# Graph layer on one core: the receivers of the edges are loaded first, and other setup work moves behind the count

## The diff under test

The receivers have a semaphore of their own (`dst_in`) and are loaded first, as soon as their area is prepared; the loads of the senders wait for theirs, and only the edge features wait for the clearing of `attr`, which GpSimd does last. The row `fill` is loaded behind the edge loads. ScalarE no longer waits for the angle before it issues the table fill. The one-hot ring has eight tiles instead of four, and the loops around it do eight tiles a turn. Of `xr` only the four extra columns are cleared. Clearing `stat2`, the angle of the cosine, the float copies of the receivers and the cosine itself come behind the one-hot loop.

```diff
-        hot_p = la(4, P, dt=BF16)
-        hot_c = la(4, COLS, dt=BF16)
+        hot_p = la(8, P, dt=BF16)
+        hot_c = la(8, COLS, dt=BF16)
...
-            sp.dma_start(fill, a["L0_gnn_b_comb"].rearrange("(o n) -> o n", o=1).to_broadcast([P, C])).then_inc(fill_in, 16)
-            sp.wait_ge(pool_init, 4)
             n_full = FULL_LANES * NT
-            for k, name in enumerate(("dst", "src")):
-                sp.dma_start(ends[0:FULL_LANES, k], a[name][0:n_full].rearrange("(p t) -> p t", t=NT)).then_inc(edges_in, 16)
-                sp.dma_start(ends[FULL_LANES:FULL_LANES + 1, k, 0:LAST_LANE], a[name][n_full:E].rearrange("(p t) -> p t", p=1)).then_inc(edges_in, 16)
+            for k, (name, landed) in enumerate((("dst", dst_in), ("src", edges_in))):
+                sp.wait_ge(pool_init, 1 + 2 * k)
+                sp.dma_start(ends[0:FULL_LANES, k], a[name][0:n_full].rearrange("(p t) -> p t", t=NT)).then_inc(landed, 16)
+                sp.dma_start(ends[FULL_LANES:FULL_LANES + 1, k, 0:LAST_LANE], a[name][n_full:E].rearrange("(p t) -> p t", p=1)).then_inc(landed, 16)
...
+            sp.dma_start(fill, a["L0_gnn_b_comb"].rearrange("(o n) -> o n", o=1).to_broadcast([P, C])).then_inc(fill_in, 16)
             load(st_qkv, a["L0_mix_w_qkv"].rearrange("(k p) n -> p k n", p=P))
...
             part112 = FULL_LANES // 16 * 16
+            sp.wait_ge(pool_init, 4)
             load(attr[0:part112], a["edge_attr_64"][0:part112 * NT, :].rearrange("(p t) c -> p t c", t=NT))
...
             g.iota(ends[:, 1], pattern=[[0, NT]], base=0, channel_multiplier=0).then_inc(pool_init, 1)
-            g.memset(attr, 0.0).then_inc(pool_init, 1)
...
+            g.memset(attr, 0.0).then_inc(pool_init, 1)
             pool.wait_ge(weights_in, 16 * N_WEIGHTS)
...
             sc.preload_act_table(ACT.Sin)
-            act.wait_ge(angle_ready, 1)
-            sc.activation(cut2, cut2, ACT.Sin).then_inc(cos_ready, 1)
             act.wait_ge(fill_in, 16)
             act.dma_start(agg_tab.rearrange("(p r) c -> p r c", p=P), fill.unsqueeze(1).to_broadcast([P, TABLE // P, C])).then_inc(table_filled, 16)
-
-            sc.preload_act_table_set("natural_log_exp_and_others")
             act.wait_ge(weights_in, 16 * N_WEIGHTS)
...
             ins.then_inc(halves_ready, 1)
+            act.wait_ge(angle_ready, 1)
+            sc.activation(cut2, cut2, ACT.Sin).then_inc(cos_ready, 1)
+            sc.preload_act_table_set("natural_log_exp_and_others")
             act.wait_ge(slots_ready, 1)
...
-            v.memset(xr, 1.0)
+            v.memset(xr[:, :, :, C:C + 4], 1.0)
             v.memset(rms[:], 0.0)
-            v.memset(stat2[:], 0.0)
             chain(v.memset(dot2[:], 0.0))
             dve.wait_ge(constants_ready, 3)
-            dve.wait_ge(edges_in, 96)
+            dve.wait_ge(dst_in, 32)
+
+            v.tensor_scalar(ei[:, 0], ends[:, 0], 2, 127, ALU.logical_shift_right, ALU.bitwise_and)
...
+            v.tensor_copy(dst_p, ei[:, 0])
+            chain(v.tensor_copy(dst_c, ei[:, 1]))
...
-            PEEL_E = 4 + NT % 4
-            for t in range(PEEL_E):
-                hot(t, t % 4, t - 3)
-            with dve.Fori(0, (NT - PEEL_E) // 4) as i:
-                for k in range(4):
-                    hot(i * 4 + (PEEL_E + k), (PEEL_E + k) % 4, i * 4 + (PEEL_E + k - 3))
+            PEEL_E = 8 + NT % 8
+            for t in range(PEEL_E):
+                hot(t, t % 8, t - 7)
+            with dve.Fori(0, (NT - PEEL_E) // 8) as i:
+                for k in range(8):
+                    hot(i * 8 + (PEEL_E + k), (PEEL_E + k) % 8, i * 8 + (PEEL_E + k - 7))
+            v.memset(stat2[:], 0.0)
+            dve.wait_ge(edges_in, 64)
             chain(v.tensor_scalar(cut2, cut, -1.0, None, ALU.mult))
...
```

More of the change, by code:

```diff
@@ L340, in graph_layer @@
         edges_in = sem("edges_in")
+        dst_in = sem("dst_in")
         table_filled = sem("table_filled")
@@ L949, in _, with hot @@
             v.memset(acc, 0.0)
-            v.memset(xr, 1.0)
+            v.memset(xr[:, :, :, C:C + 4], 1.0)
             v.memset(rms[:], 0.0)
-            v.memset(stat2[:], 0.0)
             chain(v.memset(dot2[:], 0.0))
             dve.wait_ge(constants_ready, 3)
-            dve.wait_ge(edges_in, 96)
+            dve.wait_ge(dst_in, 32)
+            v.tensor_scalar(ei[:, 0], ends[:, 0], 2, 127, ALU.logical_shift_right, ALU.bitwise_and)
+            v.tensor_scalar(ei[:, 1], ends[:, 0], 9, 2, ALU.logical_shift_right, ALU.logical_shift_left)
+            chain(v.tensor_scalar(ei[:, 2], ends[:, 0], 3, None, ALU.bitwise_and))
+            chain(v.tensor_tensor(ei[:, 1], ei[:, 1], ei[:, 2], ALU.bitwise_or))
+            v.tensor_copy(dst_p, ei[:, 0])
+            chain(v.tensor_copy(dst_c, ei[:, 1]))
+            def hot(t, k, used):
+                wait(dve, hot_used, used)
+                v.tensor_scalar(hot_p[:, k], iota_h[:, 0:P], dst_p[:, bass.ds(t, 1)], None, ALU.is_equal)
+                v.tensor_scalar(hot_c[:, k], iota_h[:, 0:COLS], dst_c[:, bass.ds(t, 1)], None, ALU.is_equal).then_inc(hot_ready, 1)
+            PEEL_E = 8 + NT % 8
[6 more added lines that the diff above has]
+            dve.wait_ge(edges_in, 64)
             chain(v.tensor_scalar(cut2, cut, -1.0, None, ALU.mult))
@@ L960, in _ @@
             v.tensor_scalar(cut2, cut2, float(np.pi) / 2, None, ALU.add).then_inc(angle_ready, 1)
[L961 to L964, removed]
             v.tensor_copy(dst_f, ends[:, 0])
-            v.tensor_copy(dst_p, ei[:, 0])
-            chain(v.tensor_copy(dst_c, ei[:, 1]))
             v.tensor_copy(ident_b[:], ident[:])
-            chain(v.tensor_scalar(ei[:, 0], ends[:, 0], 0xFF00, None, ALU.bitwise_and))
+            v.tensor_scalar(ei[:, 0], ends[:, 0], 0xFF00, None, ALU.bitwise_and)
             chain(v.tensor_scalar(ei[:, 1], ends[:, 0], 0xFF, None, ALU.bitwise_and))
@@ L1467, in count_tile @@
                 ins.then_inc(counted if last else hot_used, 1)
-            PEEL_E = 4 + NT % 4
+            PEEL_E = 8 + NT % 8
             for t in range(PEEL_E):
[L1471 to L1476, removed]
+                count_tile(t % 8, t + 1, t == 0, False)
+            with pe.Fori(0, (NT - PEEL_E) // 8 - 1) as i:
+                for k in range(8):
+                    count_tile((PEEL_E + k) % 8, i * 8 + (PEEL_E + k + 1), False, False)
+            for t in range(NT - 8, NT):
+                count_tile(t % 8, t + 1, False, t == NT - 1)
             rank_totals(rk[:, 0], 1)
```

## What the kernel has to compute

```python
cut = 0.5 * (jnp.cos(edge_weight * jnp.pi / CUTOFF) + 1.0)
cut = cut * (edge_weight < CUTOFF).astype(jnp.float32)
W = (edge_feats @ W_dist + b_dist) * cut[:, None]
x_j = embed_table[node_z][senders]
msgs = x_j * W
agg = jax.ops.segment_sum(msgs, receivers, num_segments=node_feats.shape[0])
out = jnp.concatenate([node_feats, agg], axis=1) @ W_comb + b_comb
```

## Where the time went without the edit

| what | value |
|---|---|
| time, median of 3 runs | 2880.81 us (2880.16 to 2883.67) |
| the profiled execution's own time | 2879.14 us |
| its span in the profile | 2877.4 us |
| busy share of the span: TensorE, VectorE, ScalarE, GpSimd | 89%, 78%, 53%, 64% |
| VectorE clears tiles (the tile `xr` alone: 3.52 us) | 0.92 to 8.73 us |
| GpSimd clears `attr` | 1.38 to 6.69 us |
| the six edge loads are issued | 6.72 to 13.76 us |
| the row `fill` is issued, and takes to land | 0.82 us, 3.1 us |
| the first one-hot tile starts | 20.10 us |
| VectorE reads the counts | 72.80 us |
| VectorE starts the statistics of x | 80.68 us |
| granted TensorE clock, 20 to 60 us and 60 to 120 us | 1.00, then 0.53 to 0.55 |

### One profiled run, no edit

The page is one execution under the profiler, slowest core; times in us unless marked ns, Lnnn a source line. Parts: engine busy times, 40 slices in busy tenths (PEclk is TensorE's granted clock), DMA queues, the critical chain, the costliest instruction groups (busy, mean ns, idle before and its releaser), DMA issues.

```text
span 2877.4 us, 71388 instructions
## 1 busy us (share of the span) xinstructions
PE 2569.7 (89%) x18109; PEld 1934.9 (67%) x18109; DVE 2258.5 (78%) x7475; ACT 1535.9 (53%) x4099; POOL 1848.6 (64%) x1496
## 2 busy tenths in 40 slices
PE   5499999999969999999999923699999999999997
PEld 1377777777758888888888812366666666666665
DVE  7488888888759999999999977566767667676673
ACT  0277777777727888888888840222323233232331
POOL 1266666666668888888888810465566665666663
PEclk9699999999989999999999955799999999999999
DMA  8866666666579999999999911233232222323221
GB/s 268 86 194 188 191 189 192 191 193 190 160 168 236 249 244 246 243 243 246 246 247 243 239 41 16 56 78 71 73 79 75 73 76 71 79 75 76 74 72 47
DMA packets 336450, 433.32 MB, mean 151 GB/s; under 512 B 179629, under 2 KB 257774, under 8 KB 336254
## 3 DMA queue, kind: packets, MB, share of 16 engines
q1 hardware_dynamic: 204382, 290.33, 33.4%
q0 software_dynamic: 106624, 128.86, 23.2%
q10 hardware_dynamic: 25376, 13.31, 2.5%
HBM read 251.42 MB, written 155.23 MB: 141 GB/s over the span
## 4 chain that ended last, share of the span: by engine, by line
PE 56%; DVE 20%; issue 12%; ACT 6%; DMA 3%; DVEq 2%; POOL 0%; SPq 0%; ACTq 0%; POOLq 0%
PE bank L1445 51%; DVE area L1206 5%; ACT area L844 3%; PE bank L1503 3%; DVE area L1185 3%; DVE area L1195 2%; DVE area L1260 2%; PE bank L1487 2%; DMA area<-area 2%; DMA slot_tab<-area 1%; DVE area L1289 1%; ACT area L752 1%; DVE area L1173 1%; DVEq L469 1%; DVEq L470 1%
## 5 line engine op out<-in xcount | busy, mean ns | idle before, releaser
L658 POOL DMA_INDIRECT area<-agg_tab,area x392 | 626.2, 1597 | 120.7 <-issue 90.0
L869 ACT ACTIVATE area<-bank,b_c 128x512 f32<-128x512 f32 x392 | 269.5, 688 | 721.0 <-PE bank L1445 721.0
L1445 PE MATMUL bank<-area,w_s 128*128 128x512 bf16 x2352 | 519.8, 381 | 38.6 <-DMA area<-area 36.8
L1445 PE MATMUL bank<-w_s,area 128*128 128x256 bf16 x4704 | 521.4, 273 | 0.0
L1445 PEld LDWEIGHTS bank<-w_s,area 128*128 128x128 bf16 x4704 | 460.3, 98 | 63.5
L689 POOL DMA_INDIRECT area<-layer_out,area x196 | 206.6, 1054 | 397.8 <-issue 225.8
L1445 PEld LDWEIGHTS bank<-area,w_s 128*128 128x128 bf16 x2352 | 227.6, 98 | 320.0 <-issue 44.4
L1445 PE MATMUL bank<-area 128*128 128x257 f32 (+5 forms) x1693 | 293.6, 346 | 61.0 <-DVE area L978 28.9
L1445 PEld LDWEIGHTS bank<-area 128*128 128x128 f32 (+4 forms) x1693 | 218.6, 168 | 119.7 <-DVE area L978 41.3
L1445 PE MATMUL bank<-wc_s,area 128*128 128x256 bf16 (+1 forms) x2352 | 276.2, 275 | 16.4 <-DVE area L1185 16.4
L1393 DVE TENSOR_TENSOR area<-area 128x512 bf16<-128x512 f32 x392 | 271.4, 692 | 13.4
(11 more groups left out here) (299 smaller groups left out, 5059.9 us busy)
## 6 DMA issues: line engine op xcount, KB each, us to landing
area<-in_x SPq DMA_DIRECT2D x194, 512.0 KB, 4.4
xs_tab<-area SPq DMA_DIRECT2D x98, 512.0 KB, 3.3
area<-xs_tab SPq DMA_DIRECT2D x98, 512.0 KB, 6.7
layer_out<-area SPq DMA_DIRECT2D x97, 512.0 KB
agg_tab<-area ACTq DMA_DIRECT2D x1, 12800.0 KB, 58.7
area<-agg_tab,area POOLq DMA_INDIRECT x392
area<-layer_out,area POOLq DMA_INDIRECT x196
area<-row_tab,area POOLq DMA_INDIRECT x196
```

Of the source, the lines that this page charges most:

```text
L658: g.indirect_dma_start(x_r[:, k, j], None, agg_tab, bass.IndirectOffsetOnAxis(ap=idx_b[:, k, j:j + 1], axis=0), bounds_check=TABLE - 1, co ...
L869: sc.activation(h_f[:, m % 4], psum[2 + m % 4][:], ACT.Gelu_apprx_tanh, bias=b1_c[:, m:m + 1]).then_inc(h_act, 1)
L1445: return t_.matmul(o, lhs, rhs, start=first, stop=last)
```

## Timing with the edit

Faster: a run takes 0.54% less time than it did.

The changed kernel took 2865.96 us (median of 5 runs, 2864.18 to 2867.69), the kernel before 2880.81 us: a ratio of 0.9946, with a 95% interval of 0.9933 to 0.9959, or 14.85 us less. A time here is the median of several executions; a profile shows one of them. The profiled execution took 2864.18 us, with a span of 2862.5 us against 2877.4.

The account below looks back on a forecast made before the run. The slot table's store before the first edge part was taken to bound the gain: issued 16 us earlier, but held by the table fill, leaving 9 to 13 us. Forecast 2869.5 us, between 2865 and 2875.5.

Parts of the forecast that it names:

- The store would be issued 16 us earlier, near 63 us: Slot table's store ahead of the first layer stage: issued near 63 us instead of 79.16 us, 16 us earlier.
- The one-hot tiles would start near 7 us: Start of VectorE's one-hot loop: near 7 instead of 20.1 us, 13 us earlier, through the earlier receivers' load.
- Turns of eight would save 5 to 6 us: One-hot loop: VectorE loses some 0.4 us at each of 23 turns; eleven turns instead save 5 to 6 us.
- The work moved behind the loop would cost 3 us: Behind the one-hot loop: clearing the statistics, the angle and the copies give back 3 us before the store.
- The fill would be done near 70 us, the store would wait 7 us behind it and gain only 9 to 13 us: ScalarE's queue: table fill done near 70 us, store some 7 us behind it, landing at 101 to 105 us.
- What the gather gains, the end would gain: From GpSimd's first slot-table gather to the end: stages run one behind another, so its gain, 9 to 13 us, carries through.
- The fill limits what an earlier store can gain: Store behind the table fill on ScalarE's queue: gain is 9 to 13 us and not the 16 us of earlier issue.
- The way to the other side: Earlier loads crowd the fill, ending at 76 us, and x loads delay the store: about 2882 us; slower had chance 0.03.

## Review

### Why the prediction was right, and where it missed

The main cause of the 14.85 us: the slot table's store, which everything in the edge part of stage A waits for, was issued 14.63 us earlier (64.53 instead of 79.16 us) and its first reader on GpSimd started 13.65 us earlier (101.22 instead of 114.87 us). Nothing between there and stage C gave that back: its first matmul came 13.57 us earlier. The prediction named this path and this store; it gave 2869.5 us (2865 to 2875.5), and 2865.96 us was measured, 1 us above the range's lower end, then 2867.08 us when the changed kernel was timed again.

- **The store would be issued 16 us earlier, near 63 us.** It was 14.6 us. The sum held by luck in part, because two misses offset each other: the loop started 3.3 us later than forecast and took some 2 us less.
- **The one-hot tiles would start near 7 us.** They started at 10.34 us. GpSimd's clearing of the edge features had been moved to 4.09 to 9.41 us, beside VectorE's first two integer operations, which took 3.72 and 3.65 us where such an operation takes 0.2 us otherwise. With the clearing given to ScalarE they took 0.21 and 0.20 us and the tiles started at 7.08 us. The Trainium skill has this in "SBUF — State Buffer", under "Who interferes with whom": VectorE in a two-port mode and GpSimd take turns on a shared pair of ports for whole instructions. The trace agrees, as both operations ended within 0.13 us of the clearing.
- **Turns of eight would save 5 to 6 us.** The tiles took 7.64 us less, but mostly not for that reason. With ring and turns of four put back they took 47.98 us and not 52.09, so 4.1 us came with the loop's new place, cause not found. With only the ring at four they took 46.76 us: the turns of eight were worth 1.2 us, and the ring 2.3 us. The idle gap does belong to the turn (it stood once in eight tiles with a ring of four), but a longer body brings its own gaps, so halving the turns does not halve the loss. This step had the wrong size and left out the ring's depth.
- **The work moved behind the loop would cost 3 us.** It cost 2.8 us.
- **The fill would be done near 70 us, the store would wait 7 us behind it and gain only 9 to 13 us.** This is the term that was mis-sized. The forecast of 70 us came from the landing of the fill (76.4 us before), and by that measure it missed: the fill landed at 75.8 us, and at 74.0 us in the second profile, though 15 of the 16 engines had reported by 73.1 us in the first. What came near 70 us was the end of its bulk (387 GB/s until 68 us, 266, then 55). Nor did the store wait for the landing, or for the bulk's end on all engines, and then take 34.9 us. It was issued at 64.53 us and its first piece moved at 69.2 us, where with idle engines, before the change, that took 1.0 us (80.1 us from an issue at 79.16). So it waited some 3.6 us and not 7. The whole wait for it grew by 1.0 us in the first profile and 2.4 us in the second (35.9 and 37.3 us from issue to landing instead of 34.9), less than the 3.6 us because the transfer itself ran shorter (31.3 and 33.0 us from its first piece to its landing instead of 34.0); why it did, no run here shows. The prediction had this as "less where some DMA engines finish their share early", without a size.
- **What the gather gains, the end would gain, 11.3 us.** The gather gained 13.65 us, 2.3 us more, and that is most of the 3.5 us by which the time came out below it. Another 1.3 us of the span came in stage C, which the prediction did not have. In the second profile the gather was 12.1 us and the span 12.4 us ahead.
- **The fill limits what an earlier store can gain, as forecast.** With the clearing on ScalarE the store was issued at 62.28 us, 2.4 us earlier than in the second profile of the changed kernel (64.71 us), its issue alone took 6.04 us, its first piece moved at 70.5 us, and the gather came 1.0 us later than there. With the store on SyncE's queue as well, away from the fill, the gather came at 101.72 us, between the 101.22 and 102.76 us of the changed kernel's two profiles. So the limit is the DMA engines' work and not only the queue. The Trainium skill says in "DMA: Bandwidth & Descriptors", under "Queues, rings and completion order", that each DMA engine goes round between the queues it has work for. The trace agrees: with the store on another queue its first piece moved at 66.4 us, and the fill went on beside it at 230 to 250 GB/s instead of 387 and landed at 78.8 us.
- **The way to the other side, the fill held up until 76 us and the store delayed by the other loads,** did not come true as a delay. The fill's landing did stay near 76 us, but its rate fell some 5 us earlier than before the change, and the store went by that.

The ring and turns of eight can't be seen in the time: put back to four, with all else of the change, the kernel took 2868.35 us, a ratio of 0.9946 to the kernel before, and the changed kernel has 0.9946 and 0.9948, each give or take 4 to 5 us. In the profiles they are worth 2.0 to 3.5 us at the first gather (104.74 us without them, 101.22 and 102.76 us with them). So 10.1 of the 13.65 us at the gather are the earlier receivers, the shorter clearing and the work moved away from ahead of the loop. These were not run one by one, so their shares are read from the two profiles: 9.76 us at the loop's start, less 2.8 us behind it, and 4.1 us in the unchanged loop at its new place, together 11.1 us at the store's issue.

In stage C the changed kernel gained 1.3 us more (14.9 us at the end, 13.57 us at the first matmul). TensorE's clock gave and took there: the first 48 matmuls took 12.01 instead of 13.48 us at a mean granted clock of 0.80 instead of 0.70, between the two levels of 0.50 (1.2 GHz) and 1.00 (2.4 GHz), and the next 48 took 12.71 instead of 11.85 us. Both together leave 0.4 us (14.0 us ahead); the rest came at a granted clock of 1.00 in both kernels, and its cause stays open. In the second profile it was not there at the end.

### What to carry to other kernels

Where a chain of setup ends in a small, slow store, shorten the chain only until the store meets the large transfers on the same DMA engines; past that point an earlier issue bought nothing that could be measured here (2.4 us earlier, and no gain), and issuing the big transfer 8.2 us earlier among the others mostly swapped it with them. Work on GpSimd that is moved "out of the way" can block VectorE until it ends (here two operations of 0.2 us took 3.7 us beside a clearing of 5.32 us), so look at what VectorE does in that very stretch. When a queue's large transfer "lands", ask whether the one behind it really waits for that: here the store began 6.6 us before the fill's landing. And time a loop's pieces before crediting a gap to the turn or the ring: the profile's releaser named TensorE for a gap that neither followed the ring's depth nor shrank in proportion to the turns.

### What the runs showed of the hardware that was not expected

- One and the same VectorE loop of four tiles took 2.16 us a turn in the kernel before and 1.96 us behind a different start of the program, 4.1 us over 98 tiles; the gap at its turn was 0.34 us and 0.22 us. In the kernel before it was the same at granted clocks of 1.00 and 0.50. The cause stays open.
- A DMA's issue on an engine's queue can itself be long while a large transfer is ahead of it: 6.04, 2.73, 2.04, 2.97 and 2.23 us for the slot store issued at 62.3, 64.5, 64.7, 65.4 and 66.9 us, against 0.41 us at 68.1 and 79.2 us and 0.38 us on the other queue at 62.3 us.
- A fill issued 8.2 us earlier (4.06 instead of 12.22 us) brought the end of its bulk forward by about 2 us, but put its landing back (80.6 instead of 75.8 us) and delayed the weights beside it by 11.5 us.
- A transfer's landing can lie far behind its bulk: the fill of 12.8 MB landed at 75.8 us, though the rate had fallen to 10 GB/s from 72 us on and the store behind it had been under way since 69.2 us.
